# Chunks of the landmark attention: normalising products moved from VectorE to GpSimd, with its indirect transfers placed between them

## What was changed

GpSimd gets the multiplication `normalise` of every chunk; VectorE keeps the turning and the reciprocals. On VectorE the copy of the transposed maxima (`max_rows`) and the first reduction of the next row (`row_max(k + 2, 0)`) now stand directly behind the last maximum, and the second `turn_reciprocals` behind them. `turn_reciprocals` waits for the product that read the same half of `r_all` one chunk before. On GpSimd the 32 placements no longer run in a block: two or three of them follow each of the twelve products of chunks 2 to 7 of batch 2. The fetches of the expert results for group k + 3 follow the products of chunk k of batch 3.

```diff
--- before.py
+++ after.py
@@ -678,17 +678,17 @@
                 products(pool, step, b, waiting)
                 assert count[0] == POOL_STEPS, count[0]
 
-            def place_rows():
-
-                pool.wait_ge(S["r_zero"], 16 * (BLOCKS * BLOCK * D // P // 1024))
-                for n in range(FT):
-                    if n % 4 == 0:
-                        pool.wait_ge(S["r_rows"], n // 4 + 1)
-                    for k in range(2):
-                        j = 2 * n + k
-                        pool.indirect_dma_start(
-                            rows_dram, bass.IndirectOffsetOnAxis(ap=place[:, j:j + 1], axis=0),
-                            xd[n // 4][:, n % 4, :], None).then_inc(S["r_placed"], 16)
+            def place_rows(entries):
+
+                for j in entries:
+                    n = j // 2
+                    if j == 0:
+                        pool.wait_ge(S["r_zero"], 16 * (BLOCKS * BLOCK * D // P // 1024))
+                    if j % 8 == 0:
+                        pool.wait_ge(S["r_rows"], j // 8 + 1)
+                    pool.indirect_dma_start(
+                        rows_dram, bass.IndirectOffsetOnAxis(ap=place[:, j:j + 1], axis=0),
+                        xd[n // 4][:, n % 4, :], None).then_inc(S["r_placed"], 16)
 
             def fetch_weights(c):
 
@@ -710,31 +710,55 @@
                     pool.wait_ge(S["f_out"], 2 * (c - 1))
                 rows(w2b_s[c % 2], w2b, up_rows[:, c:c + 1], "f_w2b")
 
-            def fetch_sums():
-
-                for i in range(2):
-                    pool.wait_ge(S[f"f_stored{i}"], 8 * DUOS)
-                for g in range(CH):
-                    if g >= 3:
-                        pool.wait_ge(S["c_done"], g - 2)
-                    for i in range(4):
-                        j = 4 * g + i
-                        pool.indirect_dma_start(
-                            sum_y[g % 3][:, i, :], None,
-                            y_dram, bass.IndirectOffsetOnAxis(ap=place[:, j:j + 1], axis=0)).then_inc(S[f"c_y{g % 3}"], 16)
+            def fetch_sums(g):
+
+                if g >= 3:
+                    pool.wait_ge(S["c_done"], g - 2)
+                for i in range(4):
+                    j = 4 * g + i
+                    pool.indirect_dma_start(
+                        sum_y[g % 3][:, i, :], None,
+                        y_dram, bass.IndirectOffsetOnAxis(ap=place[:, j:j + 1], axis=0)).then_inc(S[f"c_y{g % 3}"], 16)
+
+            def normalise(b, kp, g, par, w):
+                cp = C9 * b + kp
+                if cp == 0 and g == 0:
+                    pool.wait_ge(S["r_zero"], 16 * (BLOCKS * BLOCK * D // P // 1024))
+                pool.wait_ge(S["rt_ready"], 2 * cp + g + 1)
+                pool.wait_ge(S["u_ready"], past(2 * cp + g + 1))
+                if g == 0:
+                    pool.wait_ge(S["out_ps"], past(2 * cp) if first(kp) else past(2 * cp - 2))
+                pool.tensor_tensor(o_sb[par][:, g, 0:w], r_all[:, g, 0:w], u_sb[:, par, g, 0:w], ALU.mult).then_inc(
+                    S["o_ready"], 1)
+
+            def chunk(b, k):
+
+                for g in range(2):
+                    normalise(b, k, g, k % 2, 512 if k < CH else P)
+                    if b == NB - 2 and 2 <= k < CH:
+                        place_rows(range(32 * (2 * k + g - 4) // 12, 32 * (2 * k + g - 3) // 12))
 
             pool.wait_ge(s_const, 16)
             pool.wait_ge(s_xin, 32)
             angles(pool, step, 1, rnd)
-            for b in range(1, NB):
-                tokens(b)
-            pool.wait_ge(S["r_place"], 1)
-            fetch_weights(0)
-            fetch_weights(1)
-            place_rows()
-            for c in range(2, DUOS):
-                fetch_weights(c)
-            fetch_sums()
+            for b in range(NB):
+                if b + 1 < NB:
+                    tokens(b + 1)
+                if b == NB - 2:
+                    pool.wait_ge(S["r_place"], 1)
+                    fetch_weights(0)
+                    fetch_weights(1)
+                if b == NB - 1:
+                    for c in range(2, DUOS):
+                        fetch_weights(c)
+                    for i in range(2):
+                        pool.wait_ge(S[f"f_stored{i}"], 8 * DUOS)
+                    for g in range(3):
+                        fetch_sums(g)
+                for k in range(C9):
+                    chunk(b, k)
+                    if b == NB - 1 and k + 3 < CH:
+                        fetch_sums(k + 3)
 
 
         @block.scalar
@@ -1174,20 +1198,11 @@
                 n = w // 32
                 if g == 0:
                     dve.wait_ge(S["rd_ready"], cp + 1)
+                if cp:
+                    dve.wait_ge(S["o_ready"], 2 * cp - 1 + g)
                 dve.transpose(r_all[:, g, 0:w].rearrange("p (n h d) -> p n h d", n=n, h=2),
                               rd[:, 0:n, 2 * g:2 * g + 2].rearrange("p n (h o) -> p n h o", o=1).to_broadcast(
                                   [P, n, 2, DH])).then_inc(S["rt_ready"], 1)
-
-            def normalise(b, kp, g, par, w):
-                cp = C9 * b + kp
-                if cp == 0 and g == 0:
-                    dve.wait_ge(S["r_zero"], 16 * (BLOCKS * BLOCK * D // P // 1024))
-                dve.wait_ge(S["rt_ready"], 2 * cp + g + 1)
-                dve.wait_ge(S["u_ready"], past(2 * cp + g + 1))
-                if g == 0:
-                    dve.wait_ge(S["out_ps"], past(2 * cp) if first(kp) else past(2 * cp - 2))
-                dve.tensor_tensor(o_sb[par][:, g, 0:w], r_all[:, g, 0:w], u_sb[:, par, g, 0:w], ALU.mult).then_inc(
-                    S["o_ready"], 1)
 
             def text_out(b):
                 cp = C9 * b + CH
@@ -1209,20 +1224,17 @@
                     row_max(b, k + 1, 2, False)
                 if prev:
                     turn_reciprocals(b, k - 1, 0, 512)
-                    normalise(b, k - 1, 0, 1 - par, 512)
                 else:
                     mixed_values(b, 1)
                 between(0)
                 if k + 1 < CH:
                     row_max(b, k + 1, 3, False)
-                if prev:
-                    turn_reciprocals(b, k - 1, 1, 512)
                 if k < CH:
                     max_rows(b, k + 1, P if k + 1 == CH else 512)
                 if k + 2 <= CH:
                     row_max(b, k + 2, 0, k + 2 == CH)
                 if prev:
-                    normalise(b, k - 1, 1, 1 - par, 512)
+                    turn_reciprocals(b, k - 1, 1, 512)
                 between(1)
 
             routed = [0]
@@ -1362,8 +1374,6 @@
                 reciprocals(b, CH, P)
                 turn_reciprocals(b, CH, 0, P)
                 turn_reciprocals(b, CH, 1, P)
-                normalise(b, CH, 0, 0, P)
-                normalise(b, CH, 1, 0, P)
                 if b == NB - 2:
                     turned_rows(0)
                 text_out(b)
```

## The program it belongs to

```python
# h: 4 batches of 4096 path tokens + 128 text tokens, width 256
attn1 = softmax(q @ k_l.T)                 # n x 64 per head: the "chunks"
attn2 = softmax(q_l @ k_l.T); attn3 = softmax(q_l @ k.T)
out = attn1 @ (pinv(attn2) @ (attn3 @ v))  # sums and their denominators
h = h + out @ Wout + bout
# experts, on the first 2048 tokens of batch 0 as the kernel stores them
y[tok] += weight * (gelu(x @ w1A[e].T @ w1B[e]) @ w2A[e].T @ w2B[e])
h = h + y
```

## Where the time went without the edit

| | us |
|---|---|
| median of 3 runs | 1148.57 (1143.57 to 1149.79) |
| profiled execution, own time | 1145.41 |
| its span | 1143.3 |
| TensorE matmul busy | 980.3 (86%) |
| VectorE busy | 699.2 (61%) |
| ScalarE busy | 509.4 (45%) |
| GpSimd busy | 245.4 (21%) |
| `load_duo`, issue to landing, median | 5.3 (12 loads of 512 KB, by the page: `ql_bd` 5.3, `kl_bd` 5.2) |

### Its profile

How to read it: one execution, slowest core, us unless ns; L and a number is a source line. 1 busy time by engine, 2 the same in 40 slices (tenths; PEclk the granted TensorE clock), 3 DMA queues, 4 the chain that set the end, 5 groups by cost and what they waited for, 6 DMA issues and landing times.

```text
span 1143.3 us, 23230 instructions
## 1 busy us (share of the span) xinstructions
PE 980.3 (86%) x10056; PEld 539.6 (47%) x10056; DVE 699.2 (61%) x1113; ACT 509.4 (45%) x831; POOL 245.4 (21%) x349
## 2 busy tenths in 40 slices
PE   3788897999877887998878979999999988897998
PEld 1556442445654432346545324455666665532445
DVE  6758645885495448874776369842223367636984
ACT  1123564554235555552345645543434313564653
POOL 5513000000550000003650003712545220001220
PEclk9979898999798989999789989999999979998999
DMA  8000000011100001012030002435566410000331
GB/s 333 5 1 2 3 1 1 38 56 61 62 2 2 2 1 37 38 56 104 1 94 2 1 1 98 152 113 154 196 220 197 140 38 2 2 1 30 119 139 79
DMA packets 27919, 73.89 MB, mean 65 GB/s; under 512 B 5285, under 2 KB 6569, under 8 KB 27690
## 3 DMA queue, kind: packets, MB, share of 16 engines
q1 hardware_dynamic: 19754, 48.29, 11.6%
q0 software_dynamic: 8064, 24.13, 6.6%
HBM read 36.22 MB, written 36.18 MB: 63 GB/s over the span
## 4 chain that ended last, share of the span: by engine, by line
PE 51%; DVE 20%; issue 5%; ACT 4%; DMA 2%; POOL 0%; SPq 0%; DVEq 0%; ACTq 0%
PE ps L1770 7%; DVE m3part L1080 6%; PE ps L1607 5%; DVE arena L1153 5%; PE ps L1873 4%; PE ps L1889 3%; PE ps L1594 3%; PE ps L1750 3%; PE ps L1754 3%; PE ps L1567 2%; ACT prob L793 2%; PE ps L1701 2%; DVE r_all L1177 2%; PE ps L1560 2%; PE ps L1733 2%
## 5 line engine op out<-in xcount | busy, mean ns | idle before, releaser
L1153 DVE TENSOR_REDUCE arena<-ps 128x16 bf16<-128x1024 f32 x132 | 161.0, 1219 | 84.2 <-PE ps L1701 74.1
L1080 DVE TENSOR_REDUCE m3part<-ps 128x2 f32<-128x1024 f32 x128 | 152.7, 1219 | 54.1 <-PE ps L1560 53.9
L835 ACT ACTIVATE prob<-ps 128x512 f32<-128x512 f32 (+1 forms) x288 | 147.8, 559 | 60.2 <-PE ps L1733 54.5
L793 ACT ACTIVATE prob<-ps 128x1024 f32<-128x1024 f32 x128 | 126.6, 1024 | 74.0 <-PE ps L1567 73.8
L1607 PE MATMUL ps<-arena 64*64 64x64 f32 x3840 | 139.3, 231 | 9.0 <-ACT arena L802 3.2
L1607 PEld LDWEIGHTS ps<-arena 64*64 64x64 f32 x3840 | 128.5, 145 | 30.8 <-issue 14.8
L802 ACT ACTIVATE arena<-ps 128x512 f32<-128x512 f32 x96 | 57.0, 596 | 99.8 <-PE ps L1607 98.8
L458 POOL TENSOR_TENSOR arena<-xb,sb_const 128x512 f32<-128x512 f32 x7 | 7.7, 1106 | 396.4 <-DMA xb<-x 396.1
L895 ACT ACTIVATE prob<-ps 128x512 f32<-128x512 f32 x96 | 52.0, 595 | 81.5 <-PE ps L1873 81.5
L1560 PE MATMUL ps<-coef_t,g 64*128 64x512 bf16 x256 | 50.4, 408 | 38.0 <-DVE m3part L1080 36.6
L848 ACT ACTIVATE out_sb<-ps 128x512 f32<-128x512 f32 x64 | 38.2, 597 | 95.2 <-PE ps L1770 95.2
(11 more groups left out here) (291 smaller groups left out, 1474.0 us busy)
## 6 DMA issues: line engine op xcount, KB each, us to landing
out<-out_sb SPq DMA_DIRECT2D x32, 512.0 KB, 2.6
rows_dram<-o_even SPq DMA_DIRECT2D x12, 512.0 KB, 9.0
y_dram<-prob SPq DMA_DIRECT2D x12, 512.0 KB, 3.1
arena<-out SPq DMA_DIRECT2D x6, 512.0 KB, 5.3
ql_bd<-rows_dram SPq DMA_DIRECT2D x6, 512.0 KB, 5.3
kl_bd<-rows_dram SPq DMA_DIRECT2D x6, 512.0 KB, 5.2
arena<-out SPq DMA_DIRECT2D x8, 256.0 KB, 3.0
out<-arena SPq DMA_DIRECT2D x8, 256.0 KB, 2.0
```

Source lines behind the costliest of these rows:

```text
L793: act.activation(p3[:, a:a + 2, :].rearrange("p n (e c) -> p e n c", e=2), ps[:, bank:bank + 2, :].rearrange("p e (n c) -> p e n c", n=2), ...
L835: act.activation(p1[:, g, pp, 0:w], ps[:, 2 + pp % 2, 0:w], ACT.Exp).then_inc(S["p1_ready"], 1)
L1080: ins = dve.tensor_reduce(m3part[:, p:p + 2, u % CH], ps[:, bank:bank + 2, :], AX.X, ALU.max)
L1153: dve.tensor_reduce(halves[:, :, MAXROW:MAXROW + 8], ps[:, 0:2, :].rearrange("p a (h c) -> p a h c", c=LM), AX.X, ALU.max).then_inc(S["s1m ...
```

## Timing with the edit

Change in run time: +3.1%.

The change makes the kernel slower: 1183.23 us (1180.52 to 1183.9, 4 runs) against 1149.06 us in the same job. The ratio is 1.0308, with a 95% interval of 1.0276 to 1.034: 34 us.

What follows compares the result with a forecast made beforehand. The prediction took TensorE to be nearly always busy in a chunk, with the change acting on its small gaps. Its terms, -16 + 21 + 13 = +18 us, gave 1166 us, range 1150 to 1178 us.

Steps and rivals of the forecast that it cites:

- closed gaps: TensorE's wait before turning the maxima vanishes, about 0.5 us in each of 28 chunks, 2 us more in last batch: -16 us.
- late second products: TensorE waits about 0.75 us for GpSimd's second product before the projection in each of 28 chunks: +21 us.
- late load: Last placements, behind chunk 7's last product, delay the load of experts' first rows; TensorE stands still before last projections: +13 us.

## Review

### Why the forecast had the sign right and the size wrong

The forecast was 1166 us, with a range up to 1178. It expected -16 us from closed gaps, +21 us from late second products and +13 us from a late load of experts' rows. Measured were 1183 us, 34 us more than before.

**Main cause: the new order on VectorE together with products on GpSimd.** With the second spreading of reciprocals put back ahead of the copy of the maxima, and all products still on GpSimd, the kernel took 1158.6 us, 24.7 us less than the change. With the new order alone, and every product on VectorE, it took 1158.1 us; the kernel before took 1147.4 us beside these two runs. So each half by itself costs 11 us (with the products on GpSimd this is mostly the late load), and the two together 34. The profile says why. The spreading (0.70 us) used to run while TensorE turned the maxima. Behind the copy and the next reduction that time is idle (0.49 us in each such chunk), and the spreading pushes back the second product and the next chunk's maxima. A product of 0.69 us on VectorE still comes nearly in time: TensorE's matmuls waited 0.9 us for products in the whole kernel. GpSimd's product of 1.27 us comes in time in the old order (no such wait), but not in the new one: 17.4 us in front of projections. The new order also lets the second product run beside VectorE's own work of batch 3: its 32 `scalar_tensor_tensor` took 982 ns on average, and 728 with the old order put back.

**The failed step: -16 us from closed gaps.** The forecast took the 0.51 us gap in front of the turning of the maxima from one chunk of batch 1 and gave it to 28 chunks. Before, VectorE took row statistics (1.40 us) for the expert layer in that chunk, and the same gap stood in the two chunks behind it. In an ordinary chunk of batch 0 of the kernel before there is no gap to close:

```profile
232.10 0.40 PE L1718 MATMUL ps<-identb,arena 128*128 128x128 bf16 x4
```

Before, this wait came to 3.1, 4.2, 5.8 and 8.0 us in the four batches, 21.1 us in all, in 21 waits; so there was enough to gain. After, it was 2.1, 2.2, 6.2 and 11.2 us, 21.7 in all. What batches 0 and 1 saved (3.0 us), batches 2 and 3 lost (3.6 us), so the term was +0.6 instead of -16 us. This error of 17 us is as large as the distance between forecast and result. The other two terms came out 5 us smaller than forecast (17.4 and 11.6 us), so that the three measured terms make 29.6 of the 34 us; the other 4.6 were not traced one by one. They offset those 5 us, so that the total error looks like that of the one term: a coincidence of size.

**Why the gaps of batches 2 and 3 grew.** The forecast took the first product of 0.69 us off VectorE and left the durations of its other instructions as they were. They weren't fixed. The 32 `scalar_tensor_tensor` of batch 3 took 478 ns each before and 982 ns after; the 16 `tensor_scalar` of batch 2 took 406 ns before and 868 ns after. The kernel before with idle products on GpSimd, which no engine waited for, showed 731 ns for the first kind, its chunks of batch 3 took 78.6 instead of 74.5 us, and the wait for the fourth maximum was 28.5 us in the whole kernel. The order does its part: alone, with no product on GpSimd, it raised this wait to 26.0 us. With the products on GpSimd and the old order it was 19.9 us, so even there only 1.2 of the 21.1 us were gained. The Trainium skill, "SBUF — State Buffer", section "Who interferes with whom", says that a VectorE instruction with two SBUF inputs contends with a GpSimd instruction that reads SBUF, that one in a two-port mode, which `tensor_scalar` can enter, contends with GpSimd, and that on trn2 a `tensor_reduce` never does. The trace agrees: the first two kinds doubled as said, and reductions of the row maxima took 1219 ns on average before and 1218 after.

**Late second products: right, 21 us forecast, 17.4 us of waits measured.** The forecast worked this out from one chunk: reduction, spreading and a product of 1.26 us that end 0.75 us after TensorE wants them. The waits are 0.68 us in the chunk of batch 1 and at most 1.0 us, in 23 places instead of 28. The forecast named GpSimd's slower product and the order together, and the runs bear it out: with the old order the same 1.27 us product ends 2.3 us before TensorE wants it, and with the second product back on VectorE in the new order TensorE's matmuls do not wait for products either (the kernel took 1170.6 us, 12.7 us less). Neither alone makes the product late.

**The late load: right in kind, 13 us forecast, 11.6 us measured.** TensorE waited 11.0 us for the first load and 1.3 for the second, against 2.7 in all before: 9.6 us more. Another 2.0 us went to the clock, of which the forecast said nothing: TensorE had stood idle for 11.0 us, its granted clock then read 0.50 from 783.4 to 787.0 us (1.2 GHz, the lower of its two levels), and turning the experts' rows took 1.97 instead of 1.09 us. With the placements finished two chunks earlier the kernel took 1173.3 us, 10 us less, and the turning 1.09 us. The size came out near 13 us partly by luck. The forecast had the last placement issued 18 us later than before; it was 33 us (743.4 to 776.9), of which 13 us are the delay that the whole kernel had by then (the store of batch 2's sixth chunk went from 748.3 to 761.6), so TensorE itself was late as well and waited less. And the forecast let 5.3 us pass between the last placement and the load, as before (743.4 to 748.7). That time was not the placement's alone: the sync engine issued a store at 748.3, and the load right behind it. After, the load was issued 2.4 us behind the placement.

**In the old order the products on GpSimd cost little by themselves.** With them the chunks of batches 0 and 1 are 1.1 and 4.5 us shorter than before, those of batch 3 are 1.0 us longer, and batch 2 is 12.5 us longer, 8.5 of which are the wait for the late load (9.9 + 1.3 - 2.7) and about 2 the lower clock behind it (the turning took 1.97 us there too). That kernel with early placements was not run, so whether it would beat the kernel before stays open. Open is also why the kernel with idle products took 12.7 us more by its medians, where its profiled span is 8.9 us longer.

### What to carry to other kernels

Where a change has two halves, time each alone: here each cost 11 us by itself, and both together 34. A gap is worth what it comes to over the whole stage, not what one chunk shows times the number of chunks: sum the wait by stage before multiplying. Work that leaves a busy engine brings little if the order of what stays leaves its old slot idle; look for which instruction fills the time in which the engine waits for another, and keep it there. When work moves between GpSimd and VectorE, expect instructions of VectorE that run beside it to change their durations, and place the product beside reductions from PSUM rather than beside work with two SBUF inputs. A long wait of TensorE can cost more than its length, since the work behind it may run at the lower clock.

### What the runs showed of the hardware

- Two `scalar_tensor_tensor` (128x256, f32) on VectorE took 0.87 us alone and 1.85 to 2.14 us beside a 128x512 product on GpSimd. That product took 1.27 us alone, 1.41 us where VectorE's instruction began 0.16 us before it, and 1.78 us in the run with idle products. A single one of those VectorE instructions reached 1775 ns. VectorE's own 128x512 product took 1.81 instead of 0.69 us where one on GpSimd started at the same time.
- After 11.0 us in which TensorE waited for a load, its granted clock read 0.50 for 3.6 us, and the same eight matmuls took 1.97 instead of 1.09 us. After a wait of 9.9 us in another run they took 1.97 us as well; with no such wait, 1.09.
- Issuing indirect transfers on GpSimd had no such effect: in the kernel before, `tensor_scalar` stayed between 394 and 420 ns while placements were issued.
- A placement of 128 rows holds GpSimd for about 1.27 us (0.97 and 0.30 between two), as long as a 128x512 product; three of them between two products delay the next by 3.8 us.
